# Band loads one slot later, bands used seven slots behind, and three-deep transposed buffers in a transformer layer on eight cores

## The chip, the cores and the metric

The kernel runs on the eight cores of one Trainium2 chip, all with the same program on different data, in one launch. No core sends anything to another. The metric is the device time of the slowest core in microseconds (us), as the median over runs. Engines are named PE (TensorE), DVE (VectorE), ACT (ScalarE), POOL (GpSimd) and SP (SyncE, which here only issues DMAs).

## The reference, cut to what matters

```python
x = x + attn(layernorm(x))       # x: (32, 256, 128) fp32, 16 heads of width 8
#  score = q.k / sqrt(8) + q.rel_emb_k[clip(k - q, -64, 64) + 64]
#  ctx   = softmax(score) @ v + sum_k p[q, k] * rel_emb_v[clip(k - q, -64, 64) + 64]
x = x + moe(layernorm(x))        # 8 experts, hidden 256, top 2
#  each expert: (silu(x @ w0) * (x @ w1)) @ wo, weighted by the softmax of the two best gate logits
```

Each core has four of the 32 sequences, called blocks b = 0 to 3. The relative part of the context needs, for every query, the 128 probabilities around its own position: a band that lies askew in the probability matrix.

## The kernel before, in words

**Slots.** Everything is written out by hand in slots, and each engine runs its own program through the same slots in order. Slot s of 0 to 63 handles one eighth of the queries (32) of eight heads of a block: eight slots make a unit u (half of a block's heads), sixteen make a block. `scores(s)` on PE writes logits into a pair of PSUM banks, `max_of(s)` on DVE takes the row maximum, `softmax(s)` on ACT writes the exponentials into `prob`, and one slot later (LT = 1) `transposes` on PE and `take_pT` on ACT put them transposed into `pT`. Up to slot 27 two pairs of banks take turns for logits; from slot 28 (FFN_SLOT) one pair serves alone, and the other belongs to the experts.

**The band.** SP stores the near columns of `prob` to a scratch tensor in memory (`store_p`, one DMA a slot) and reads the band back askew into `prel` (`load_prel`, four DMAs for a pair of slots). SP's queue is strict: `load_prel` for the pair that ends with slot t stands behind `store_p(t+1)`, and it waits until the stores of both slots have landed. Five slots behind (LB = 5) PE transposes the band (`band_transposes`, line 547) and DVE, or ACT from slot 28 on, takes it into `rT`. `context(hu)` on PE (lines 571 to 577) works on four slots at once from `pT`, `rT` and `pm`, which POOL makes with `mask_far`. It stands at slot LB + 4(hu + 1), straight after the scores.

**The one bank for the rest.** All small steps share the bank LX in a fixed order, given in half-slots hs (two a slot). Steps ahead of a block's attention have their place in PRE: SUMS (statistics), NORM, ROWS_T, PROJECT, HI and LO (q and k and their split into two parts), STACK0 to STACK3 and SPREAD0 to SPREAD3 (q and k spread out for the score matmuls), VALUES. FIRST overrides some of them for blocks 0 and 1. Steps behind the attention have theirs in POST, counted from the end of the block plus LB: CX, CN_T, OUT_PROJ, NORM_2, XS, GATE, and WEIGHTS (the gate weights, on DVE).

**Orders within a slot.** DVE runs `max_of`, then `take_context`, then `chain(2*slot)`, then the experts' work, `take_rT`, `chain(2*slot+1)`. Inside DVE's `chain(hs)` the order is gate_pair, gate_weights, lo_parts, `normalise`, sums, normalise_2, take_qk, take_values, `take_spread`. `normalise(b)` first waits for POOL's `rstd_1(b)`, which stands in POOL's program in the slot of SUMS behind `mask_far`. POOL also splits the expert weights (`split_weights`, slots 0 to 11) and builds `a2` (`build_a2`, four instructions of line 361, in the slot after each STACK). The scores of a unit's first slot ask for

```python
pe.wait_ge(s_a1, 2 * (u + 1))     # take_spread on DVE, both halves of the unit
pe.wait_ge(s_a2, 4 * NG * u)      # build_a2 on POOL
```

**Experts.** Each expert of each block is two halves. One half stands in each slot from slot 28 on for 48 slots, then two a slot for eight slots.

Of the kernel before, what the change touches and what calls it, by code (L numbers as in the profile page):

```python
# [23 lines left out]
P = 128  # L24
# [4 lines left out]
NC = S // P  # L29
# [15 lines left out]

LT, LB = 1, 5

PRE = {"SUMS": -38, "NORM": -34, "ROWS_T": -30, "PROJECT": -26, "HI": -24, "LO": -22, "STACK0": -14, "VALUES": -13,
       "STACK1": -8, "SPREAD0": -6, "SPREAD1": -4, "STACK2": -2, "STACK3": 0, "SPREAD2": 8, "SPREAD3": 10}
FIRST = {("SUMS", 1): 1, ("NORM", 1): 6, ("ROWS_T", 1): 14, ("PROJECT", 1): 16, ("HI", 1): 18, ("LO", 1): 20,  # L50
         ("VALUES", 1): 19, ("STACK0", 1): 22, ("VALUES", 0): 2, ("STACK2", 0): 0, ("STACK3", 0): 4}
POST = {"CX0": -6, "CX1": 2, "CN_T": 4, "OUT_PROJ": 6, "NORM_2": 9, "XS": 10, "GATE": 12, "GE": 14, "GATE_SUM": 15, "WEIGHTS": 16}
FAR_T, FAR_P = 6, 12
W_SLOT = {1: (0, 2), 0: (4, 1)}

FFN_SLOT = 28
FILL = [1] * 48 + [2] * 8
# [31 lines left out]
def layer_program(nc, x, w_qkv, small, sel_in, ek_win, pick_in, w0, w1, wo, out):  # L89
    ctx = ExitStack()  # L90
    with ctx:
# [48 lines left out]
        nmax = sb("nmax", [P, 2, NG])  # L140
        prob = sb("prob", [P, 2, UH, NG, S])
        prel = sb("prel", [P, UH, NG, P])
        pT = sb("pT", [P, 2, HU, NG, NC, GH, QS])
        rT = sb("rT", [P, 2, HU, NG * P])
        pm = sb("pm", [P, 2, 2, NG, GH, QS])
        cT = sb("cT", [P, 4, S])
# [20 lines left out]

        boot = prob[:, 1, :, :, :].rearrange("p n x k -> p (n x k)")
        stage = (ffn[:, :, :].rearrange("p j t -> p (j t)"), boot[:, UH * S:UH * S + NE * HID])
        sel_f = boot[:, 0:4 * P]  # L170
# [98 lines left out]
        def _(sp):  # L269
# [23 lines left out]
            def store_p(s):  # L293
                u, n = divmod(s, UH)
                sp.wait_ge(s_exp, NG * (s + 1))
                if u >= 1:
                    sp.wait_ge(s_pr[n // 2], u * 64)
                k0, k1, i0 = near(n)
                sp.dma_start(scr_cols(n, i0, k1 - k0), prob[:, u % 2, n, :, k0:k1]).then_inc(s_pw[n // 2], 16)

# [11 lines left out]
            for slot in range(SLOTS + 1):  # L312
                if slot < UH * NU:
                    store_p(slot)
                t = slot - 1
                if 0 <= t < UH * NU and t % 2 == 1:
                    load_prel(t // UH, t % UH - 1)
                for b in range(NB):
                    if slot == ACC_SLOT[NE * b + NE - 1] + 1:
                        sp.wait_ge(s_acc, NC * NE * (b + 1))  # L320
                        sp.dma_start(out_v[b], resid[:, b, :, :]).then_inc(s_out, 16)
# [3 lines left out]
        def _(gp_):  # L325
# [39 lines left out]
            def mask_far(t):  # L365
# [4 lines left out]
                gp_.wait_ge(s_pt, t + 1)  # L370
                if hu >= 2:
                    gp_.wait_ge(s_pv, hu - 1)
                if t == 2:
                    gp_.wait_ge(s_tri, 6)
                gp_.tensor_tensor(pm[:, hu % 2, i, :, :, :], pT[:, hu % 2, n % HU, :, c, :, :],  # L375
                                  tri[:, n - 2, :].unsqueeze(1).unsqueeze(1).to_broadcast([P, NG, GH, QS]),
# [56 lines left out]
        def _(pe):  # L433
# [93 lines left out]
            def transposes(t):  # L527
# [4 lines left out]
                for g2 in range(NG):  # L532
                    for kc in range(NC):
                        last = tr(PT[:, S * g2 + P * kc:S * g2 + P * kc + P], prob[:, v % 2, n, g2, P * kc:P * kc + P],  # L534
                                  ident)
# [192 lines left out]
        def _(act):  # L728
# [68 lines left out]
            def softmax(slot):  # L797
                u, n = divmod(slot, UH)
                act.wait_ge(s_mx, slot + 1)
                if u >= 2:  # L800
                    act.wait_ge(s_pt_ps, UH * (u - 2) + n + 1)
                    act.wait_ge(s_pw[n // 2], (u - 1) * 32)
                if slot == UH:
                    act.wait_ge(s_part, 2 * NE)
                    act.wait_ge(s_e[1], 8)
                    act.wait_ge(s_selr, NG + 1)
                for g2 in range(NG):
                    f(prob[:, u % 2, n, g2, :], logits(slot)[:, g2, 0:S], ACT.Exp,  # L808
                      bias=nmax[:, slot % 2, g2:g2 + 1], scale=1.0).then_inc(s_exp, 1)

            def take_pT(t):
                hu, hp = divmod(t, HU)
                act.wait_ge(s_pt_ps, t + 1)
                if hu >= 2:
                    act.wait_ge(s_pv, hu - 1)
                f(pT[:, hu % 2, hp, :, :, :, :].rearrange("p x c h q -> p (x c) h q"),  # L816
                  PT[:, :].rearrange("p (a q h) -> p a h q", a=NG * NC, h=GH), ACT.Copy).then_inc(s_pt, 1)

            def take_rT(t):
                hu, hp = divmod(t, HU)  # L820
                act.wait_ge(s_rt_ps, t + 1)
# [36 lines left out]
        def _(dve):  # L858
# [337 lines left out]
```

## Time and profile before

| what | value |
|---|---|
| median of 3 runs (lowest to highest) | 272.42 us (272.32 to 273.12) |
| the profiled execution | 272.51 us |
| its spans on the eight cores | 268.0 to 270.7 us |
| PE busy, slowest core (core 2) | 247.8 us (92%) |
| DVE, ACT, POOL busy | 176.2 (65%), 142.3 (53%), 89.0 us (33%) |
| DMA in flight, mean | 86 GB/s |

The span of a core runs from its first to its last instruction; the time is the whole device time, so the profiled execution has 1.8 us outside its longest span. Busy shares are averages over a stage without experts (slots 0 to 27, up to about 97 us), one with attention and experts together, and one with experts alone from about 221 us.

### The profile page before, as it was taken

What the parts mean: (1) busy time and instruction counts of PE and PEld (TensorE: products, weight loads), DVE (VectorE), ACT (ScalarE), POOL (GpSimd) and SP (SyncE); (2) the same over time, 40 slices, a digit from 0 to 9 for tenths busy, and PEclk for the clock granted to TensorE, in tenths of its full rate; (3) what the DMA queues carried; (4) which work ended last, traced back from release to release, by engine and by line L of the source; (5) the groups of instructions that cost most, each with busy time, mean ns of one, the idle gap of its engine ahead of it and who ended that gap; (6) DMA issues with size and microseconds to landing.
All of it is one profiled execution on the core that took longest, in us unless ns stands there. A gap on an engine that the chain in (4) does not pass through costs nothing.

```text
span 270.7 us, 8901 instructions; the slowest of 8 cores (268.0 to 270.7 us)
## 1 busy us (share of the span) xinstructions
PE 247.8 (92%) x3470; PEld 209.1 (77%) x3470; DVE 176.2 (65%) x422; ACT 142.3 (53%) x321; POOL 89.0 (33%) x159
## 2 busy tenths in 40 slices
PE   6759979998898898999999999999999999888993
PEld 2337657786677687888998898888988889877993
DVE  4977754575576679447674686365657555379883
ACT  1135654746456475756575757575757572322220
POOL 4506999698022344702123154311111210010000
PEclk9765888999999999999999999999999999999999
DMA  6993543543455454434353444444444442000000
GB/s 120 268 281 107 114 102 74 116 118 71 101 107 118 87 105 80 75 71 91 63 91 59 88 91 96 75 90 90 73 76 88 92 92 41 2 0 4 19 2 19
DMA packets 42473, 23.40 MB, mean 86 GB/s; under 512 B 8512, under 2 KB 41664, under 8 KB 42432
## 3 DMA queue, kind: packets, MB, share of 16 engines
q1 hardware_dynamic: 42432, 22.84, 39.8%
q8 instruction: 28, 0.46, 0.8%
q14 instruction: 13, 0.11, 0.3%
HBM read 13.19 MB, written 9.63 MB: 84 GB/s over the span
## 4 chain that ended last, share of the span: by engine, by line
PE 68%; DMA 11%; DVE 10%; SPq 4%; issue 4%; ACT 2%; DVEq 0%; ACTq 0%
PE o_b L612 11%; PE pt_b L534 7%; PE s_b L522 6%; DMA pscr<-prob 6%; PE h_b L598 5%; PE rt_b L571 5%; PE s_b L513 4%; DMA prel<-pscr 4%; PE h_b L600 4%; PE h_b L599 4%; PE rt_b L547 4%; SPq L309 4%; PE rt_b L574 2%; DVE nmax L961 2%; PE lx_b L465 2%
## 5 line engine op out<-in xcount | busy, mean ns | idle before, releaser
L961 DVE TENSOR_REDUCE nmax<-s_b 128x2 f32<-128x512 f32 x50 | 34.5, 689 | 41.7 <-PE s_b L522 41.6
L808 ACT ACTIVATE prob<-s_b,nmax 128x256 f32<-128x256 f32 x100 | 42.0, 471 | 35.5 <-DVE nmax L961 35.5
L375 POOL TENSOR_TENSOR pm<-pT,tri 128x256 f32<-128x256 f32 x32 | 23.4, 732 | 91.6 <-ACT pT L816 89.7
L816 ACT ACTIVATE pT<-pt_b 128x512 f32<-128x512 f32 x64 | 38.3, 599 | 12.6 <-PE pt_b L534 11.2
L534 PE MATMUL pt_b<-small_sb,prob 128*128 128x128 f32 x256 | 39.8, 280 | 0.0
L612 PE MATMUL o_b<-wo_sb,ffn 128*128 128x128 f32 x256 | 34.2, 276 | 3.5 <-DVE resid L1053 3.4
L361 POOL TENSOR_TENSOR a<-qk,head 128x256 fp32r<-128x256 f32 x56 | 32.6, 614 | 10.1 <-ACT qk L748 10.1
L612 PEld LDWEIGHTS o_b<-wo_sb,ffn 128*128 128x128 f32 x256 | 31.2, 191 | 4.5 <-DVE ffn L1042 3.7
L598 PE MATMUL h_b<-xw_hi,w_hi 128*128 128x256 f32 x100 | 31.8, 318 | 0.0
L534 PEld LDWEIGHTS pt_b<-small_sb,prob 128*128 128x128 f32 x256 | 31.1, 146 | 0.4 <-issue 0.2
L547 PE MATMUL rt_b<-small_sb,prel 128*128 128x128 f32 x128 | 25.2, 279 | 4.2 <-DMA prel<-pscr 3.5
L824 ACT ACTIVATE rT<-rt_b 128x256 f32<-128x256 f32 x41 | 15.7, 384 | 25.2 <-PE rt_b L547 25.2
L513 PE MATMUL s_b<-qk,a 128*128 128x256 f32 x100 | 24.8, 330 | 3.8 <-DVE qk L955 3.4
L600 PE MATMUL h_b<-xw_hi,w_lo 128*128 128x256 f32 x100 | 28.2, 282 | 0.0
L599 PE MATMUL h_b<-xw_lo,w_hi 128*128 128x256 f32 x100 | 28.0, 280 | 0.0
L522 PE MATMUL s_b<-ek,a 64*32 64x72 f32 (+15 forms) x800 | 23.3, 291 | 0.0
L571 PE MATMUL rt_b<-pT,val 128*32 128x128 f32 x512 | 20.4, 275 | 1.8 <-issue 1.0
L839 ACT ACTIVATE ffn<-h_b 128x512 f32<-128x512 f32 x25 | 15.0, 601 | 11.2 <-PE h_b L600 11.2
L547 PEld LDWEIGHTS rt_b<-small_sb,prel 128*128 128x128 f32 x128 | 15.4, 142 | 6.7 <-issue 5.6
L598 PEld LDWEIGHTS h_b<-xw_hi,w_hi 128*128 128x128 f32 x100 | 18.8, 188 | 2.2 <-issue 0.7
L1036 DVE SCALAR_TENSOR_TENSOR ffn<-ffn,h_b 128x512 f32<-128x512 f32 x25 | 17.0, 681 | 5.2 <-ACT ffn L839 5.2
L1053 DVE SCALAR_TENSOR_TENSOR resid<-o_b,wf,resid 128x128 f32<-128x128 f32 x64 | 19.3, 343 | 1.3 <-PE o_b L612 1.3
(157 smaller groups left out, 489.6 us busy)
## 6 DMA issues: line engine op xcount, KB each, us to landing
prel<-pscr SPq DMA_DIRECT2D x128, 64.0 KB, 2.9
pscr<-prob SPq DMA_DIRECT2D x32, 160.0 KB, 3.0
pscr<-prob SPq DMA_DIRECT2D x16, 128.0 KB, 3.1
pscr<-prob SPq DMA_DIRECT2D x16, 96.0 KB, 3.1
prob<-w SPq DMA_DIRECT2D x1, 1024.0 KB, 11.1
ffn<-w SPq DMA_DIRECT2D x1, 1024.0 KB, 13.5
resid<-x SPq DMA_DIRECT2D x4, 128.0 KB, 5.9
out<-resid SPq DMA_DIRECT2D x4, 128.0 KB, 2.5
```

Source lines behind the costliest of these rows:

```text
L513: mm(o[:, g2, 0:S], a2[:, u % 2, g2, QS * n:QS * n + QS, :].rearrange("p q h -> p (q h)"), qk[:, b % 2, 2 * half + g2, 1, :], start=True, ...
L522: last = mm(o[32 * i:32 * i + 32, g2, k0:k0 + width], a1[rows, u % 2, oct_, :, :].rearrange("p q h -> p (q h)"), ek[rows, c, j0:j0 + width ...
L534: last = tr(PT[:, S * g2 + P * kc:S * g2 + P * kc + P], prob[:, v % 2, n, g2, P * kc:P * kc + P], ident)
L547: last = tr(RT[:, P * g2:P * g2 + P], prel[:, n, g2, :], ident)
L571: mm(o_of(g2, m), val[:, b % 2, kc, UH * half + GH * g2 + m, :], pT[:, k, :, g2, kc, m, :], start=(kc == 0), stop=False)
L598: mm(o_m, w01_hi[:, i, e, cols], xw_hi[:, b % 2, :], start=True, stop=False)
L599: mm(o_m, w01_hi[:, i, e, cols], xw_lo[:, b % 2, :], start=False, stop=False)
L600: last = mm(o_m, w01_lo[:, i, e, cols], xw_hi[:, b % 2, :], start=False, stop=True)
L612: last = mm(OB[:, D * c:D * c + D], act_of[j % RING][:, S * m + P * c:S * m + P * c + P], wo_sb[:, e, m, :], start=(m == 0), stop=(m == NM ...
L808: f(prob[:, u % 2, n, g2, :], logits(slot)[:, g2, 0:S], ACT.Exp, bias=nmax[:, slot % 2, g2:g2 + 1], scale=1.0).then_inc(s_exp, 1)
L816: f(pT[:, hu % 2, hp, :, :, :, :].rearrange("p x c h q -> p (x c) h q"), PT[:, :].rearrange("p (a q h) -> p a h q", a=NG * NC, h=GH), ACT. ...
L961: V.tensor_reduce(nmax[:, slot % 2, :], logits(slot)[:, :, 0:S], AX.X, ALU.max, negate=True).then_inc(s_mx, 1)
```

## The change

The load of a pair's band stands behind the store of slot t+2 instead of t+1. Bands are used seven slots behind instead of five, and context and everything in POST move with them by two slots. As the transposed probabilities now live longer, `pT`, `rT` and `pm` become three deep, and `prob` shrinks to one unit so that it all fits; the weights that were staged in the second half of `prob` at the start are staged in `pT`. Experts start at slot 30. The places of PRE, FIRST and FAR_P in the shared bank are chosen anew.

```diff
-LT, LB = 1, 5
+LT, LB = 1, 7
+DEEP = 3
-PRE = {"SUMS": -38, "NORM": -34, "ROWS_T": -30, "PROJECT": -26, "HI": -24, "LO": -22, "STACK0": -14, "VALUES": -13,
-       "STACK1": -8, "SPREAD0": -6, "SPREAD1": -4, "STACK2": -2, "STACK3": 0, "SPREAD2": 8, "SPREAD3": 10}
+PRE = {"SUMS": -38, "NORM": -34, "ROWS_T": -30, "PROJECT": -28, "HI": -26, "LO": -24, "STACK0": -18, "STACK1": -10,
+       "VALUES": -9, "SPREAD0": -4, "SPREAD1": -2, "STACK2": 0, "STACK3": 6, "SPREAD2": 10, "SPREAD3": 12}
 FIRST = {("SUMS", 1): 1, ("NORM", 1): 6, ("ROWS_T", 1): 14, ("PROJECT", 1): 16, ("HI", 1): 18, ("LO", 1): 20,
-         ("VALUES", 1): 19, ("STACK0", 1): 22, ("VALUES", 0): 2, ("STACK2", 0): 0, ("STACK3", 0): 4}
+         ("VALUES", 1): 19, ("STACK0", 1): 22, ("STACK1", 1): 24, ("VALUES", 0): 2, ("STACK3", 0): 4}
 POST = {"CX0": -6, "CX1": 2, "CN_T": 4, "OUT_PROJ": 6, "NORM_2": 9, "XS": 10, "GATE": 12, "GE": 14, "GATE_SUM": 15, "WEIGHTS": 16}
-FAR_T, FAR_P = 6, 12
+FAR_T, FAR_P = 6, 13
-FFN_SLOT = 28
+FFN_SLOT = 30
...
-        prob = sb("prob", [P, 2, UH, NG, S])
+        prob = sb("prob", [P, UH, NG, S])
-        pT = sb("pT", [P, 2, HU, NG, NC, GH, QS])
-        rT = sb("rT", [P, 2, HU, NG * P])
-        pm = sb("pm", [P, 2, 2, NG, GH, QS])
+        pT = sb("pT", [P, DEEP, HU, NG, NC, GH, QS])
+        rT = sb("rT", [P, DEEP, HU, NG * P])
+        pm = sb("pm", [P, DEEP, 2, NG, GH, QS])
...
-        boot = prob[:, 1, :, :, :].rearrange("p n x k -> p (n x k)")
-        stage = (ffn[:, :, :].rearrange("p j t -> p (j t)"), boot[:, UH * S:UH * S + NE * HID])
+        boot = pT[:, 1].rearrange("p n x c h q -> p (n x c h q)")
+        stage = (ffn[:, :, :].rearrange("p j t -> p (j t)"), pT[:, 2].rearrange("p n x c h q -> p (n x c h q)"))
...
-                t = slot - 1
+                t = slot - 2
                 if 0 <= t < UH * NU and t % 2 == 1:
                     load_prel(t // UH, t % UH - 1)
...
             def softmax(slot):
-                if u >= 2:
-                    act.wait_ge(s_pt_ps, UH * (u - 2) + n + 1)
-                    act.wait_ge(s_pw[n // 2], (u - 1) * 32)
-                if slot == UH:
-                    act.wait_ge(s_part, 2 * NE)
-                    act.wait_ge(s_e[1], 8)
-                    act.wait_ge(s_selr, NG + 1)
+                if u >= 1:
+                    act.wait_ge(s_pt_ps, UH * (u - 1) + n + 1)
+                    act.wait_ge(s_pw[n // 2], u * 32)
...
             def take_pT(t):
+                if t == HU:
+                    act.wait_ge(s_e[1], 8)
+                    act.wait_ge(s_selr, NG + 1)
+                if t == 2 * HU:
+                    act.wait_ge(s_part, 2 * NE)
-                if hu >= 2:
-                    act.wait_ge(s_pv, hu - 1)
+                if hu >= DEEP:
+                    act.wait_ge(s_pv, hu - DEEP + 1)
```

The same step from `hu % 2` to `hu % DEEP`, with its wait, is made in `mask_far`, `context` and both `take_rT`.

## Rows read from the trace of the kernel before

**Rows 1.** Spans and mean granted TensorE clock of the cores.

```profile
core 1: 268.4 us, clock 1.000
core 2: 270.7 us, clock 0.962
...
core 7: 269.8 us, clock 0.962
```

**Rows 2.** Waits of PE, core 2, whole span: us in total, times, longest.

```profile
PE rt_b L547 <- DMA prel<-pscr: 3.5, 4, 2.0
```

**Rows 3.** The chain that ended last, core 2: start, us, what.

```profile
29.87 2.98 DMA pscr<-prob
...
34.99 3.19 DMA prel<-pscr
```

**Rows 4.** PE in order of time, core 2, slots 7 and 16.

```profile
38.32 0.41 PE L547 MATMUL rt_b<-small_sb,prel 128*128 128x128 f32 x2 [1.97 <-DMA prel<-pscr]
...
60.93 0.48 PE L513 MATMUL s_b<-qk,a 128*128 128x256 f32 x2
...
61.87 0.38 PE L465 MATMUL lx_b<-qk_hi,sel 32*128 32x256 f32 x1
...
62.53 0.44 PE L547 MATMUL rt_b<-small_sb,prel 128*128 128x128 f32 x2
62.81 0.60 PE L534 MATMUL pt_b<-small_sb,prob 128*128 128x128 f32 x4
```

**Rows 5.** POOL in order of time, core 2, slots 0 to 11.

```profile
22.43 0.22 POOL L335 TENSOR_SCALAR vare<-mv 128x2 f32<-128x2 f32 x1 [9.94 <-DVE mv L873]
...
48.84 1.05 POOL L385 TENSOR_TENSOR w_lo<-ffn,w_hi 128x256 fp32r<-128x256 f32 x1
52.16 0.72 POOL L375 TENSOR_TENSOR pm<-pT,tri 128x256 f32<-128x256 f32 x1 [2.27 <-ACT pT L816]
```

**Rows 6.** DVE in order of time, core 2, slots 14 and 15.

```profile
58.49 1.10 DVE L905 TENSOR_TENSOR a<-lx_b,oct 128x512 f32<-128x512 f32 x1
...
61.01 1.00 DVE L880 TENSOR_SCALAR xn<-resid,mv,rstd 128x128 f32<-128x128 f32 x2 [0.54 <-POOL rstd L337]
```

**Rows 7.** POOL in order of time, core 1, the mask of slot 11.

```profile
50.98 0.73 POOL L375 TENSOR_TENSOR pm<-pT,tri 128x256 f32<-128x256 f32 x1 [0.95 <-ACT pT L816]
```

**Rows 8.** PE in order of time, core 1, slots 7 and 16.

```profile
38.25 0.41 PE L547 MATMUL rt_b<-small_sb,prel 128*128 128x128 f32 x2 [2.68 <-DMA prel<-pscr]
...
60.18 0.48 PE L513 MATMUL s_b<-qk,a 128*128 128x256 f32 x2
```

**Rows 9.** DVE in order of time, core 2, slots 29 and 31.

```profile
98.72 0.69 DVE L961 TENSOR_REDUCE nmax<-s_b 128x2 f32<-128x512 f32 x1
99.33 0.47 DVE L1029 TENSOR_SCALAR wa<-small_sb,topf,gp 128x8 f32<-128x8 f32 x1
...
102.01 0.47 DVE L866 BATCH_NORM_STATS2 stat<-resid 128x6 f32<-128x128 f32 x2
...
107.32 0.59 DVE L880 TENSOR_SCALAR xn<-resid,mv,rstd 128x128 f32<-128x128 f32 x2
```

**Rows 10.** PE in order of time, core 2, slot 30.

```profile
102.22 0.48 PE L513 MATMUL s_b<-qk,a 128*128 128x256 f32 x2
...
103.79 0.39 PE L481 MATMUL lx_b<-qk_hi,sel 128*128 128x256 f32 x1 [0.75 <-DVE a L905]
```

**Rows 11.** Stages, core 7: PE, PEld, DVE, ACT, POOL busy, PEclk, DMA, GB/s.

```profile
60.00:64.00 4.00, 4.00 (x48) 2.99 (x36) 1.17 (x3) 1.93 (x4) 3.08 (x6) 0.50 0.55 103
```

**Rows 12.** Stages, core 5.

```profile
80.00:84.00 4.00, 4.00 (x35) 3.45 (x33) 1.96 (x5) 1.48 (x4) 0.00 (x0) 0.59 0.51 70
```

**Rows 13.** Stages, core 1.

```profile
40.00:44.00 4.00, 3.73 (x92) 3.07 (x90) 2.34 (x6) 2.65 (x6) 3.84 (x7) 1.00 0.66 106
```

**Rows 14.** PE in order of time, core 7, slot 16.

```profile
58.97 0.78 PE L513 MATMUL s_b<-qk,a 128*128 128x256 f32 x2
```

**Rows 15.** PE in order of time, core 2, context(15).

```profile
231.10 0.65 PE L571 MATMUL rt_b<-pT,val 128*32 128x128 f32 x16 [0.63 <-issue]
```

More of the change, by code:

```diff
@@ L298, in store_p @@
                 k0, k1, i0 = near(n)
-                sp.dma_start(scr_cols(n, i0, k1 - k0), prob[:, u % 2, n, :, k0:k1]).then_inc(s_pw[n // 2], 16)
+                sp.dma_start(scr_cols(n, i0, k1 - k0), prob[:, n, :, k0:k1]).then_inc(s_pw[n // 2], 16)
             def load_prel(v, n):
@@ L370, in mask_far @@
                 gp_.wait_ge(s_pt, t + 1)
-                if hu >= 2:
-                    gp_.wait_ge(s_pv, hu - 1)
+                if hu >= DEEP:
+                    gp_.wait_ge(s_pv, hu - DEEP + 1)
                 if t == 2:
                     gp_.wait_ge(s_tri, 6)
-                gp_.tensor_tensor(pm[:, hu % 2, i, :, :, :], pT[:, hu % 2, n % HU, :, c, :, :],
+                gp_.tensor_tensor(pm[:, hu % DEEP, i, :, :, :], pT[:, hu % DEEP, n % HU, :, c, :, :],
                                   tri[:, n - 2, :].unsqueeze(1).unsqueeze(1).to_broadcast([P, NG, GH, QS]),
@@ L533, in transposes @@
                     for kc in range(NC):
-                        last = tr(PT[:, S * g2 + P * kc:S * g2 + P * kc + P], prob[:, v % 2, n, g2, P * kc:P * kc + P],
+                        last = tr(PT[:, S * g2 + P * kc:S * g2 + P * kc + P], prob[:, n, g2, P * kc:P * kc + P],
                                   ident)
@@ L553, in context @@
                 b, half = divmod(v, UB)
-                k = hu % 2
+                k = hu % DEEP
                 pe.wait_ge(s_v, b + 1)
@@ L799, in softmax @@
                 act.wait_ge(s_mx, slot + 1)
-                if u >= 2:
-                    act.wait_ge(s_pt_ps, UH * (u - 2) + n + 1)
-                    act.wait_ge(s_pw[n // 2], (u - 1) * 32)
-                if slot == UH:
-                    act.wait_ge(s_part, 2 * NE)
-                    act.wait_ge(s_e[1], 8)
-                    act.wait_ge(s_selr, NG + 1)
+                if u >= 1:
+                    act.wait_ge(s_pt_ps, UH * (u - 1) + n + 1)
+                    act.wait_ge(s_pw[n // 2], u * 32)
                 for g2 in range(NG):
-                    f(prob[:, u % 2, n, g2, :], logits(slot)[:, g2, 0:S], ACT.Exp,
+                    f(prob[:, n, g2, :], logits(slot)[:, g2, 0:S], ACT.Exp,
                       bias=nmax[:, slot % 2, g2:g2 + 1], scale=1.0).then_inc(s_exp, 1)
@@ L813, in take_pT @@
                 act.wait_ge(s_pt_ps, t + 1)
-                if hu >= 2:
-                    act.wait_ge(s_pv, hu - 1)
-                f(pT[:, hu % 2, hp, :, :, :, :].rearrange("p x c h q -> p (x c) h q"),
+                if t == HU:
[3 more added lines that the diff above has]
+                    act.wait_ge(s_part, 2 * NE)
+                if hu >= DEEP:
+                    act.wait_ge(s_pv, hu - DEEP + 1)
+                f(pT[:, hu % DEEP, hp, :, :, :, :].rearrange("p x c h q -> p (x c) h q"),
                   PT[:, :].rearrange("p (a q h) -> p a h q", a=NG * NC, h=GH), ACT.Copy).then_inc(s_pt, 1)
@@ L821, in take_rT @@
                 act.wait_ge(s_rt_ps, t + 1)
-                if hu >= 2:
-                    act.wait_ge(s_pv, hu - 1)
-                f(rT[:, hu % 2, hp, :], RT[:, 0:S], ACT.Copy).then_inc(s_rt, 1)
+                if hu >= DEEP:
+                    act.wait_ge(s_pv, hu - DEEP + 1)
+                f(rT[:, hu % DEEP, hp, :], RT[:, 0:S], ACT.Copy).then_inc(s_rt, 1)
             def take_context(hu):
@@ L1058, in take_rT @@
                 dve.wait_ge(s_rt_ps, t + 1)
-                if hu >= 2:
-                    dve.wait_ge(s_pv, hu - 1)
-                V.tensor_copy(rT[:, hu % 2, hp, :], RT[:, 0:S]).then_inc(s_rt, 1)
+                if hu >= DEEP:
+                    dve.wait_ge(s_pv, hu - DEEP + 1)
+                V.tensor_copy(rT[:, hu % DEEP, hp, :], RT[:, 0:S]).then_inc(s_rt, 1)
             def take_context(hu):
```

## The prediction, as it was put on record before the change was run

> **What bounds the kernel now.** I read the spans of the cores first, then PE's waits, the chain that ended last, and the engines in order of time. The cores end between 268.0 and 270.7 us, and core 2 is the slowest [rows 1]. From about slot 28 on nothing is left to say: PE is busy all the time, every core runs the same stretch in the same time, and who ends last is settled before. So the place to look is the stage without experts, where PE waits most often for the band: 3.5 us in four waits on core 2 [rows 2]. The chain shows the trip: a store of 2.98 us, then a load of 3.19 us [rows 3], and at slot 7 PE stands 1.97 us for it [rows 4], on core 1 even 2.68 us [rows 8].
>
> The second limit of that stage is POOL. It starts on its splits at 22.43 us and has no gap until its last split before slot 11's mask ends at 48.84 + 1.05 = 49.89 us; the mask then starts at 52.16 us after a wait of 2.27 us for PE's pace [rows 5]. From that mask to the point where DVE can normalise block 2 it is busy without a gap, 61.01 - 52.16 = 8.85 us, and DVE there already waits 0.54 us for POOL's rstd [rows 5, 6]. On core 1 the mask had waited only 0.95 us [rows 7]. A faster PE therefore gains POOL at most 2.3 us on core 2 and 1.0 us on core 1 by slot 15.
>
> **The band trip.** Before, the last of the four loads lands 34.99 + 3.19 - 29.87 = 8.3 us after the exponentials of the pair are done [rows 3], and from there to the use some three and a half slots pass, at some 2.1 us each in this stage 7.4 us. After, the load stands two slots behind the store, so that the wait for the store overlaps with them, and five and a half slots pass, 11.5 us; of these the trip takes two slots (4.2 us), the four issues and the landing (about 5 us). Even with two microseconds of queueing more it lands ahead of its use. The band waits go, on all cores, and nothing else is issued in their place: the DMAs are the same in number, only in another order on SP. That alone would give core 2 its 3.5 us [rows 2].
>
> **What takes the place.** In the new places SPREAD1 of block 1 stands at half-slot 30, and NORM of block 2 stands there already. In DVE's chain `normalise` comes ahead of `take_spread`. Before, SPREAD1 stood at 28, a slot earlier, and its DVE part was long done at 58.49 us when DVE waited for POOL [rows 6]. Now the second half of `a1` for unit 2 is queued behind a wait for POOL's rstd, and scores(16) on PE wait for that `a1`. POOL's program up to that rstd is unchanged, instruction by instruction, so its end is bounded below: on core 2 61.01 - 2.27 = 58.74 us, on core 1 50.98 - 0.95 + 8.85 = 58.88 us [rows 5, 6, 7]. Then come the two instructions of `normalise` (1.00 us) and the spread (1.10 us) [rows 6]. So scores(16) can't start before 60.84 us on core 2 and 60.98 us on core 1, against 60.93 and 60.18 us before [rows 4, 8]. PE would be there some 3 us earlier: the waits of slots 7 to 15 are gone and two of its contexts and bands have moved later. It stands there instead. This is a wait in the place of the one removed, and on core 1 it is 0.8 us longer than what it replaces.
>
> **What is left behind scores(16).** On core 1, which has no late band wait and full clock throughout, it is 268.4 - 60.18 = 208.2 us [rows 1, 8]. To this the change adds work that was ahead of this point and is now behind it: STACK2 of block 1, 62.53 - 61.87 = 0.66 us by its like, and two bands of 62.81 - 62.53 = 0.28 us [rows 4]: 1.2 us. Behind the attention, context(14) no longer has transposes ahead of it that hide the copy of the last band; context(15) waits 0.63 us in that position [rows 15], and I take 0.4 (nothing to 0.63).
>
> A second meeting on DVE is at half-slot 62: the gate weights of block 0, NORM of block 3 and SPREAD1 of block 2 are all there, in this order, and scores(32) wait for the last. From the maximum on DVE needs 99.33 - 98.72 = 0.61 us, 102.01 - 99.33 = 2.68 us for the weights, 0.59 for normalise, and 1.10 for the spread: 5.0 us [rows 6, 9]. PE in the slot with the same work (slot 29) takes 102.22 - 98.72 = 3.5 us from the same point to the next scores [rows 9, 10]. So 1.5 us of wait, while the 0.75 us that the same weights cost at slot 30 before [rows 10] falls away: 0.7 us (0 to 1.5). The other blocks have no such triple. Two halves of experts that leave slots 28 and 29 are done in the tail; PE is busy in both, so that costs nothing; if those slots turn out bound by something else, up to 2 us.
>
> The deeper buffers and the wait on `prob` cost nothing: transposes and stores of the unit before are seven slots old. If that cover were gone, every slot of a unit would wait for PE, which the DVE and ACT spans would show at once.
>
> Sum of spans: core 1 60.98 + 208.2 + 1.2 + 0.4 + 0.7 = 271.5 us; core 2, with the same remainder, 271.3 us. That is 0.8 us above the 270.7 us of before.
>
> **The clock.** At the new wait PE idles about 3 us. What an idle PE costs beyond the idling is seen on three cores. Core 7 waited 1.32 us at 58 us, and its clock then stood at half (0.50) for 60 to 64 us and beyond [rows 11]; from its scores(16) to the end it needs 269.8 - 58.97 = 210.8 us, 2.6 more than core 1 [rows 1, 14]. On core 5 the clock stood at 0.59 in 80 to 84 us after a wait, worth 0.41 x 4 = 1.6 us [rows 12]. On core 1 the wait of 2.68 us was followed by full clock [rows 8, 13]. So a long wait costs 0 to 2.6 us more, and not on every core. As the slowest of eight counts and several would lie within 0.5 us of each other, I take one with the smaller loss, 1.7 us.
>
> The Trainium skill (TensorE: Matmul & The Clock Gate, HAM oscillation) puts the penalty of a throttled stretch at half its duration. By that rule core 7's stretch of 60 to 64 us costs 2.0 us and the sum would be 271.5 + 2.0 = 273.5 us of span. The trace agrees in size, with its 2.6 us over a longer stretch.
>
> **Forecast.** 271.5 + 1.7 = 273.2 us of span. The profiled execution had 272.51 - 270.7 = 1.8 us outside its span and lay 0.1 us above the median of the runs: 274.9 us. A difference of 0.3% (0.8 us) is about what a measurement of this kernel can tell from no change, so this is slower.
>
> **The rivals.**
> - *The clock holds* (as on core 1). The same queue, no loss: 271.5 + 1.7 = 273.2 us, on the border between no difference and slower. Chance 0.24. For it: one of the three waits compared was harmless. Against it: eight cores must all be spared.
> - *The band waits' gain is kept.* POOL's stretch or DVE's order does not decide, for instance because POOL's instructions run faster when DVE is less busy, and scores(16) start when PE arrives. Then core 2 keeps its 3.5 us and pays 0.4 and 0.7: 272.4 - 2.4 = 270.0 us, faster. It decides if POOL's rstd for block 2 comes over 2 us before 58.7 us. For it: PE's waits are what all views show. Against it: POOL had no gap in 27 us [rows 5]. Chance 0.20.
> - *Nothing moves.* The waits at slots 7 to 15 go and come back exactly at slot 16, the later terms are hidden by waits that PE has there anyway, and the clock balances: removed half-clock stretches on some cores against new ones on others. 272.4 us, chance 0.14.
> - The likeliest case, a new wait and a clock loss on one of the late cores, 274.1 to 276.5 us: chance 0.42.
>
> **Numbers.** Slower takes the likeliest case and 0.10 of the first rival: 0.52. Within 0.3%: 0.14 of the first rival and the third: 0.28. Faster: 0.20. The range reaches from 270.9 us (half of the second rival below) to 276.5 us.
>
> **What would show it.** In the profile after: band waits of PE (line 547 on the DMA) near zero; instead one wait of PE of 2 to 4 us before scores(16), put down to DVE line 905, with DVE's line 880 right before waiting for POOL's rstd; POOL without a gap from its first split to that rstd, ending near 58.7 us on core 2; a wait of 1 to 2 us before scores(32); a granted clock below 1 around 60 to 66 us on some cores; the context after the attention with one wait more. The prediction is wrong if scores(16) start before 60 us on the slowest cores, or if the stretch behind it is shorter than 209 us.

## The result, and the profile after

The changed kernel takes 276.59 us (median of 4 runs, 276.06 to 278.08), the kernel before beside it on the same chip 272.77 us (4 runs, 272.32 to 273.3): ratio 1.0148, 95% interval 1.0103 to 1.0193. It is slower, as forecast. The time lies 0.1 us above the range, and the slowing is 3.8 us where 2.5 us were forecast, about one and a half times the size. The kernel before measured 0.35 us more here than the 272.42 us that the forecast started from, so on which side of the range's end the time falls is chance; that the slowing is larger than forecast is not.

Spans and mean granted clocks of the changed kernel, answering to [rows 1]:

```profile
core 1: 271.1 us, clock 0.964
core 2: 273.7 us, clock 0.966
core 3: 275.0 us, clock 0.984
...
core 6: 270.5 us, clock 0.968
```

Waits of PE on core 3, the slowest (total, times, longest), answering to [rows 2]:

```profile
PE s_b L514 <- issue: 2.8, 1, 2.8
...
PE rt_b L572 <- issue: 1.7, 3, 0.6
...
PE lx_b L660 <- DVE a L907: 1.2, 1, 1.2
PE pt_b L535 <- ACT pT L818: 1.2, 4, 0.4
```

No wait for the band is left (lines have moved by one or two: the band's transposes are L548, the scores L514, the DVE spread L907, normalise L882). One wait of 2.8 us has come, and several small ones. The large one is before scores(16). PE, core 3, in order of time, answering to [rows 4, 8]:

```profile
58.31 0.60 PE L535 MATMUL pt_b<-small_sb,prob 128*128 128x128 f32 x4
61.68 0.77 PE L514 MATMUL s_b<-qk,a 128*128 128x256 f32 x2 [2.77 <-issue]
```

DVE, core 3, answering to [rows 6]:

```profile
57.53 0.42 DVE L1071 COPY cT<-rt_b 128x256 f32<-128x256 f32 x1 [1.42 <-PE rt_b L578]
59.50 0.99 DVE L882 TENSOR_SCALAR xn<-resid,mv,rstd 128x128 f32<-128x128 f32 x2 [1.54 <-POOL rstd L338]
60.41 1.05 DVE L907 TENSOR_TENSOR a<-lx_b,oct 128x512 f32<-128x512 f32 x1
```

POOL, core 3, answering to [rows 5]; between these two rows it has no gap:

```profile
23.02 0.22 POOL L336 TENSOR_SCALAR vare<-mv 128x2 f32<-128x2 f32 x1 [11.96 <-DVE mv L875]
...
58.74 0.72 POOL L338 TENSOR_TENSOR rstd<-vare,mhalf 128x2 f32<-128x2 f32 x1
```

Read from below: POOL ends rstd of block 2 at 59.46 us, DVE has stood 1.54 us for it, normalises, and only then does the spread of block 1 that scores(16) want; it ends at 61.46 us, and PE starts at 61.68. PE's row names no releaser ("issue"); the rows of DVE and POOL in time show who it was. The same wait is on all eight cores, 1.60 to 2.79 us, with DVE's wait for rstd of 0.37 to 1.56 us ahead of it and scores(16) at 58.91 to 61.74 us. That spread comes from where POOL begins: its `vare` row of block 1 (above at 23.02) starts at 20.27 to 23.15 us, rstd of block 2 ends 36.4 to 36.5 us later on every core, and scores(16) start 38.6 to 38.7 us later on every core. Absolute times of two profiles can differ by this start alone, so below they are also given as counted from it.

What it did to the clock, by stages (us, busy PE, PEld, DVE, ACT, POOL, then PEclk, DMA share, GB/s), core 3:

```profile
60.00:64.00 4.00, 2.32 (x22) 1.65 (x22) 2.41 (x5) 0.28 (x1) 0.88 (x2) 0.70 0.26 39
64.00:68.00 4.00, 4.00 (x32) 3.37 (x32) 1.43 (x3) 2.27 (x6) 2.33 (x4) 0.50 0.09 25
68.00:72.00 4.00, 3.92 (x61) 2.90 (x63) 2.30 (x6) 2.52 (x6) 0.00 (x0) 0.94 0.50 109
```

Of the changed kernel's later waits these two answer to [rows 10] (PE, core 3):

```profile
102.14 0.38 PE L482 MATMUL lx_b<-qk_hi,sel 128*128 128x256 f32 x1 [0.45 <-DVE lg L1007]
...
105.40 0.50 PE L514 MATMUL s_b<-qk,a 128*128 128x256 f32 x2 [0.59 <-ACT prob L805]
```

Straight after the wait at scores(16) PE has no gap, and runs for several us at 1.2 GHz. Seven cores show this; core 6, with a wait of 1.64 us, keeps a granted clock of 1.00. So core 6 is the measure of the stretch behind scores(16) without a clock loss. That stretch on core 6 after, and the one of core 1 before, which was the measure of the prediction [rows 8, 13]:

```profile
59.62:270.50 210.88, 198.48 (x2886) 174.59 (x2886) 134.05 (x334) 114.11 (x259) 46.87 (x75) 1.00 0.29 68
```

```profile
60.18:268.40 208.22, 197.08 (x2881) 173.66 (x2879) 135.03 (x334) 114.43 (x262) 46.99 (x77) 1.00 0.30 70
```

It has grown by 2.66 us: 1.40 us is work of PE that was ahead of this point (198.48 - 197.08), 1.26 us is waiting (12.40 against 11.14). On core 3 the same stretch takes 275.0 - 61.68 = 213.3 us, 2.4 more than on core 6: the clock. On the other six cores it takes 1.1 to 2.6 us more.

### The profile page after: what moved, and what is told of

Its sections match the earlier page's. It is cut to its first block, busy times and chain, and to the rows that moved or that the text cites. A ratio compares the mean times of both kernels' runs of the same rounds, so it can differ in the third digit from the quotient of the medians.

```text
span 275.0 us, 8899 instructions; the slowest of 8 cores (270.5 to 275.0 us)
## 1 busy us (share of the span) xinstructions
PE 249.8 (91%) x3470; PEld 210.6 (77%) x3470; DVE 174.1 (63%) x422; ACT 143.1 (52%) x321; POOL 89.6 (33%) x159
## 4 chain that ended last, share of the span: by engine, by line
PE 75%; DVE 11%; issue 6%; ACT 6%; DMA 1%; POOL 0%; DVEq 0%; ACTq 0%; POOLq 0%
PE o_b L613 10%; PE pt_b L535 9%; PE s_b L523 6%; PE rt_b L572 6%; PE s_b L514 5%; PE h_b L599 4%; PE rt_b L548 4%; PE h_b L601 4%; PE h_b L600 4%; DVE nmax L963 3%; PE rt_b L575 3%; ACT prob L805 2%; PE lx_b L466 2%; PE lx_b L670 1%; PE rt_b L578 1%
## 5 line engine op out<-in xcount | busy, mean ns | idle before, releaser
L963 DVE TENSOR_REDUCE nmax<-s_b 128x2 f32<-128x512 f32 x49 | 33.8, 690 | 47.9 <-PE s_b L523 47.8
L805 ACT ACTIVATE prob<-s_b,nmax 128x256 f32<-128x256 f32 x98 | 41.1, 471 | 40.5 <-DVE nmax L963 40.4
L535 PE MATMUL pt_b<-small_sb,prob 128*128 128x128 f32 x256 | 40.0, 280 | 1.4 <-ACT pT L818 1.2
L362 POOL TENSOR_TENSOR a<-qk,head 128x256 fp32r<-128x256 f32 x56 | 33.5, 628 | 18.2 <-ACT qk L749 18.2
L535 PEld LDWEIGHTS pt_b<-small_sb,prob 128*128 128x128 f32 x256 | 30.7, 145 | 2.9 <-issue 2.7
L514 PE MATMUL s_b<-qk,a 128*128 128x256 f32 x98 | 24.5, 332 | 6.4 <-issue 2.8
L548 PE MATMUL rt_b<-small_sb,prel 128*128 128x128 f32 x128 | 25.5, 282 | 0.4 <-DVE rT L1063 0.3
L572 PE MATMUL rt_b<-pT,val 128*32 128x128 f32 x512 | 20.4, 275 | 2.7 <-issue 1.7
L523 PE MATMUL s_b<-ek,a 64*32 64x144 f32 (+15 forms) x784 | 22.6, 288 | 0.0
L514 PEld LDWEIGHTS s_b<-qk,a 128*128 128x128 f32 x98 | 15.5, 199 | 8.3 <-issue 6.1
```

Of the source, the lines that this page charges most:

```text
L514: mm(o[:, g2, 0:S], a2[:, u % 2, g2, QS * n:QS * n + QS, :].rearrange("p q h -> p (q h)"), qk[:, b % 2, 2 * half + g2, 1, :], start=True, ...
L523: last = mm(o[32 * i:32 * i + 32, g2, k0:k0 + width], a1[rows, u % 2, oct_, :, :].rearrange("p q h -> p (q h)"), ek[rows, c, j0:j0 + width ...
L548: last = tr(RT[:, P * g2:P * g2 + P], prel[:, n, g2, :], ident)
L572: mm(o_of(g2, m), val[:, b % 2, kc, UH * half + GH * g2 + m, :], pT[:, k, :, g2, kc, m, :], start=(kc == 0), stop=False)
L805: f(prob[:, n, g2, :], logits(slot)[:, g2, 0:S], ACT.Exp, bias=nmax[:, slot % 2, g2:g2 + 1], scale=1.0).then_inc(s_exp, 1)
L963: V.tensor_reduce(nmax[:, slot % 2, :], logits(slot)[:, :, 0:S], AX.X, ALU.max, negate=True).then_inc(s_mx, 1)
```

## The experiments

Every ratio is to the kernel before on the same chip, five rounds, with a 95% interval. The kernel before had medians of 271.46 us (experiments 1 to 4), 271.21 us (5 to 8), 270.97 us (9 to 11) and 271.5 us (12). "After" is the changed kernel.

**1. Take NORM of block 2 out of the queue.** After, with

```diff
-         ("VALUES", 1): 19, ("STACK0", 1): 22, ("STACK1", 1): 24, ("VALUES", 0): 2, ("STACK3", 0): 4}
+         ("VALUES", 1): 19, ("STACK0", 1): 22, ("STACK1", 1): 24, ("VALUES", 0): 2, ("STACK3", 0): 4, ("NORM", 2): 31}
```

> The changed kernel with one step moved: NORM of block 2 stands at half-slot 31 instead of 30, so that on DVE the spread of unit 2 and the copy of a band no longer stand behind the wait for POOL's rstd. If that queueing is the cause: the wait of 2.8 us before scores(16) falls below 0.5 us (PE gets there near 59 us on core 3, a2 is ready near 58 us), the half clock behind it is gone on the cores that show it now, and the time falls by 2.8 + 1.7 to 2.8 us, from 276.6 to about 272 us. If the new wait only covers for something else behind it (POOL's a2, or the cores' pace in slots 16 to 31), scores(16) start no more than 1 us earlier and the time stays within 1 us of 276.6.

Measured: 272.4 us, ratio 1.0028 (0.9999 to 1.0056). Scores(16) at 57.1 to 59.3 us on the eight cores, 36.4 to 38.1 us behind POOL's start where the changed kernel had 38.6 to 38.7; POOL started at 20.4 to 22.0 us in this profile, so part of the earlier times is only the start. The slowest, on core 3:

```profile
59.25 0.47 PE L514 MATMUL s_b<-qk,a 128*128 128x256 f32 x2 [0.57 <-issue]
```

The granted clock is 1.00 on every core from 60 to 92 us. One step moved by one half-slot gives back 1.2% of the 1.5%. The queue is the cause. But parity is all it reaches; the band waits' gain doesn't show.

**2. Relieve POOL instead.** After, with POOL's splits of the experts' weights w0 from slot 16 on instead of slot 4 (the expectations of later runs call them the split of w_down's second share):

```diff
-W_SLOT = {1: (0, 2), 0: (4, 1)}
+W_SLOT = {1: (0, 2), 0: (16, 1)}
```

> The changed kernel with POOL relieved instead: the eight splits of w0 (16 instructions, about 9 us) stand in slots 16 to 23 instead of 4 to 11; DVE's order stays as the change has it. If POOL's lateness is what DVE waits for, normalise no longer waits (rstd is there before 56 us), scores(16) start when PE arrives, near 59 us, and the time is that of the run with NORM moved, about 272 us, within 0.5 us. If DVE's order costs by itself, 1 to 2 us of wait remain before scores(16), for the two normalise instructions and the spread.

Measured: 272.51 us, ratio 1.0025 (0.9993 to 1.0056); the wait before scores(16) is 0.70 to 0.77 us, the clock holds. DVE's order is untouched here: if POOL comes in time, the queue costs nothing. So it takes both, DVE's order and POOL's lateness.

**3. Keep the wait, fill it.** After, with PE doing multiplications of zeros while it waits (12 matmuls by the kernel's helper `keep_busy`, whose results nothing uses):

```diff
+                if slot == 2 * UH:
+                    keep_busy(12)
                 if slot < UH * NU:
                     scores(slot)
```

> The changed kernel with twelve matmuls on zeros put ahead of scores(16), so that PE has work in the wait (they compute nothing that is used). The wait for DVE stays: scores(16) start at the same 59 to 61.7 us as in the changed kernel. If the granted clock falls because PE idles there, it stays 1.00 in 60 to 72 us on all cores and the time falls by 1.1 to 2.8 us, to about 274.5 us. If the clock falls for another reason (load of all cores, chance), it falls in as many cores as before and the time is 276.6 us or more.

Measured: 273.96 us, ratio 1.0100 (1.0066 to 1.0135). PE, core 6, the slowest:

```profile
58.19 2.75 PE L619 MATMUL o_b<-zt 128*128 128x512 bf16 x12
60.59 0.59 PE L514 MATMUL s_b<-qk,a 128*128 128x256 f32 x2
```

and its core 3 behind it, where after had 0.70 and 0.50:

```profile
60.00:64.00 4.00, 3.91 (x66) 2.92 (x54) 2.23 (x4) 2.83 (x8) 1.69 (x3) 1.00 0.11 29
64.00:68.00 4.00, 3.84 (x88) 3.07 (x80) 2.59 (x5) 2.51 (x7) 0.63 (x2) 1.00 0.63 120
```

Scores(16) are as late (59.1 to 60.6 us, 38.7 us behind POOL's start on six cores), and the clock stays at 2.4 GHz from 56 to 76 us on all eight. Between 1.0148 and 1.0100 lies the clock, some 1.3 us, and between 1.0100 and 1.0028 the wait itself, some 2 us. Both are rough: the first two intervals overlap, and on cores 5 and 6, the two slowest of this profile, the filler outlasts the wait and starts scores(16) 0.6 us later still (39.2 and 39.3 us behind POOL's start). So the wait is worth somewhat less and the clock somewhat more. That the fill holds the clock, the profiles show without doubt.

**4. Make the queue in the kernel before.** Before, with one step moved from half-slot 28 to 30:

```diff
-         ("VALUES", 1): 19, ("STACK0", 1): 22, ("VALUES", 0): 2, ("STACK2", 0): 0, ("STACK3", 0): 4}
+         ("VALUES", 1): 19, ("STACK0", 1): 22, ("VALUES", 0): 2, ("STACK2", 0): 0, ("STACK3", 0): 4, ("SPREAD1", 1): 30}
```

> The kernel before with one step of the change: SPREAD1 of block 1 at half-slot 30 instead of 28, where NORM of block 2 stands. Everything else, the five slots of lag too, is as before. If the meeting with NORM is the cause, scores(16) start about 2.1 us after DVE can normalise, that is 1 to 2.5 us later than before on every core, and the time rises from 272.7 to 274 us or more. If the cause is the lag of seven slots or the deeper buffers, this kernel takes the time of before within 0.5 us.

Measured: 276.49 us, ratio 1.0184 (1.0142 to 1.0226), all of the slowing and more, without any other part of the change. It isn't a clean copy, though. PE, core 5, the slowest:

```profile
61.54 0.38 PE L481 MATMUL lx_b<-qk_hi,sel 128*128 128x256 f32 x1 [1.59 <-ACT qk L748]
...
63.59 0.47 PE L513 MATMUL s_b<-qk,a 128*128 128x256 f32 x2 [0.67 <-issue]
```

STACK2 stands at 30 too, and the spread waits 1.59 us for ACT to empty the bank; DVE's wait for rstd (0.83 us on that core) is only the second part. The clock stood at 0.50 from 64 to 68 us there. What it does show is how sensitive this one place is.

**5. The later bands without the new places.** After, with PRE, FIRST and FAR_P as before:

```diff
-PRE = {"SUMS": -38, "NORM": -34, "ROWS_T": -30, "PROJECT": -28, "HI": -26, "LO": -24, "STACK0": -18, "STACK1": -10,
-       "VALUES": -9, "SPREAD0": -4, "SPREAD1": -2, "STACK2": 0, "STACK3": 6, "SPREAD2": 10, "SPREAD3": 12}
+PRE = {"SUMS": -38, "NORM": -34, "ROWS_T": -30, "PROJECT": -26, "HI": -24, "LO": -22, "STACK0": -14, "VALUES": -13,
+       "STACK1": -8, "SPREAD0": -6, "SPREAD1": -4, "STACK2": -2, "STACK3": 0, "SPREAD2": 8, "SPREAD3": 10}
...
-FAR_T, FAR_P = 6, 13
+FAR_T, FAR_P = 6, 12
```

> The changed kernel with the bank's places as before (PRE, FIRST, FAR_P): the later load, the bands two slots later, the deeper buffers, the single prob and FFN_SLOT 30 stay. SPREAD1 of block 1 is back at half-slot 28, ahead of NORM of block 2 on DVE. My theory (the cost is the queue of SPREAD1 behind POOL's rstd, at half-slot 30): no wait of PE over 0.8 us before scores(16), which start between 57.5 and 59.5 us; the rest is some 210.1 us (210.8 as measured with NORM a half-slot later, less the 0.66 us of STACK2 that is ahead again), so the slowest span is 268 to 269.6 us, ratio to the kernel before 0.990 to 0.998. Rival (the later use, the deeper buffers or FFN_SLOT themselves cost time behind the attention): ratio 1.00 to 1.01 with the same scores(16). Rival (the load asked for later or the copies in one prob make waits): band or prob waits of PE over 1 us are back and the ratio is above 1.01.

Measured: 290.49 us, ratio 1.0718 (1.0675 to 1.0762).

**6. The new places without the later bands.** Before, with after's PRE, FIRST and FAR_P:

> The kernel before with the bank's new places alone (PRE, FIRST, FAR_P 13); loads, band lag, buffers and FFN_SLOT as before. My theory: both waits are there, the bands' up to slot 11 and then the queue behind rstd at scores(16), which start at 60.8 to 61.8 us as in the changed kernel whatever came before, since POOL's program bounds them; the rest is 208.2 + 0.66 for STACK2 and about 1 us of small waits, so a slowest span of 271.5 to 273.5 us, ratio 1.003 to 1.012, and less of a clock loss, since PE arrives at scores(16) later and waits under 1.5 us there. Rival (the new places cost nothing without the later bands, for PE is late enough): ratio 0.997 to 1.003. Rival (the places themselves, and not the length of the wait, cost the clock): 1.012 to 1.02.

Measured: 294.04 us, ratio 1.0857 (1.0828 to 1.0887). Both are far outside what was expected: the theories had at most 1.2%, and of the rivals only "above 1.01" covers a slowing of 7%, but with band or `prob` waits, which are not what the rows show. PE's waits, first of experiment 5, then of 6:

```profile
PE lx_b L670 <- DVE a L907: 3.6, 3, 1.2
...
PE lx_b L694 <- ACT qk L749: 3.2, 2, 1.6
PE lx_b L702 <- DVE a L907: 3.1, 2, 1.9
PE lx_b L678 <- ACT qk L749: 3.0, 2, 1.5
PE rt_b L548 <- DVE rT L1063: 2.5, 2, 1.7
```

```profile
PE lx_b L701 <- ACT qk L748: 3.7, 2, 2.1
...
PE lx_b L669 <- DVE a L905: 3.6, 3, 1.2
PE lx_b L677 <- ACT qk L748: 3.2, 2, 1.6
```

All but the last of experiment 5 are waits of the steps behind the attention for the bank `lx_b`, which another step still occupies: PE waits for a copy out of it. The reason stands in the code: a POST step's half-slot is worked out with LB in it, `2 * (UB * UH * (b + 1) + LB) + POST`, a PRE step's without. LB 7 shifts the context steps by four half-slots against the others. Each half of the change alone puts pairs of steps next to each other, with waits of up to 1.2 to 2.1 us. So the new places aren't one more idea beside the later bands, they are what makes them bearable, and neither can be priced by itself. The five rows of experiment 5 make 15.4 us of its some 19; how the rest divides I have not settled (its mean clocks are down to 0.94 to 0.96). Before scores(16), where no context step stands in the bank yet, experiment 5 had no wait, as expected, and was earlier than expected (55.2 to 57.5 us for 57.5 to 59.5). In 6 scores(16) waited 0.9 to 2.5 us, and on six cores DVE had waited 0.8 to 1.3 us for rstd before, so the queue behind rstd is there without the later bands.

**7. Both reliefs.** Experiments 1 and 2 together:

> The changed kernel with both edits together: NORM of block 2 at half-slot 31, and the split of w_down's second share moved on POOL from slots 4 on to slots 16 on. If the queue was the only thing that each removed, the second finds nothing left: ratio within 0.2% of either alone, 1.000 to 1.005, scores(16) at 57 to 59.3 us with a wait of 0.5 us or less. If POOL's stretch also slowed DVE's copies in slots 4 to 15, scores(16) start 0.5 to 1 us earlier than with one of them, and the ratio is 0.995 to 1.000.

Measured: 272.82 us, ratio 1.0054 (1.003 to 1.0078); the wait before scores(16) stays at 0.55 us. The ratio is 0.3% above either alone, with intervals that overlap: nothing is left for the second to remove. The 0.55 us I take for the spread's own way through DVE (1.05 us), which stands half a slot ahead of its use; no run moved only that.

**8. The experts later, in the kernel before:**

```diff
-FFN_SLOT = 28
+FFN_SLOT = 30
```

> The kernel before with FFN_SLOT 30 in place of 28, nothing else: two halves of experts leave slots 28 and 29 and are done in the tail. My term for this was nothing: ratio 0.998 to 1.002. Rival (slots 28 and 29 are bound by ACT, DVE or POOL, so that they keep their length without the two halves, while the tail grows by them): PE waits of 1 to 2 us in 94 to 103 us and a ratio of 1.004 to 1.008.

Measured: 274.69 us, ratio 1.0128 (1.0098 to 1.0157). The forecast's "nothing" is refuted for this kernel. PE, core 6, where [rows 10] had 0.75 us:

```profile
103.11 0.47 PE L481 MATMUL lx_b<-qk_hi,sel 128*128 128x256 f32 x1 [2.72 <-DVE a L905]
```

The two halves had covered 2.0 us of DVE's queue. Without them PE stands for all of it: 2.71 to 2.73 us on each of the eight cores, where the kernel before had 0.73 to 0.76. The clock falls here too on six of them (0.67 in 104 to 108 us on this core), while cores 2 and 5 stay at 1.00 behind the same wait.

**9. Block 0 and 1 as before, the later blocks as after.** After, with (FIRST's last line, and FAR_P)

```diff
-         ("VALUES", 1): 19, ("STACK0", 1): 22, ("STACK1", 1): 24, ("VALUES", 0): 2, ("STACK3", 0): 4}
+         ("VALUES", 1): 19, ("STACK0", 1): 22, ("STACK1", 1): 24, ("VALUES", 0): 2, ("STACK3", 0): 4,
+         ("SPREAD2", 0): 8, ("SPREAD3", 0): 10, ("SPREAD0", 1): 26, ("SPREAD1", 1): 28}
-FAR_T, FAR_P = 6, 13
+FAR_T, FAR_P = 6, 12
```

> The changed kernel with the places of the first sixteen slots as before and those of all later blocks as changed: SPREAD2 and SPREAD3 of block 0 at half-slots 8 and 10, SPREAD0 and SPREAD1 of block 1 at 26 and 28, FAR_P 12. No step of a context stage stands in the bank before half-slot 36, so that nothing meets there. My theory (the changed kernel loses by a queue at one place, and by a remainder that grew from 208.2 to 210.8 us): scores(16) start between 55.5 and 58.2 us without a wait over 0.3 us, as in the kernel with all places of before; behind it are 210.8 us, no clock loss; slowest span 267.5 to 269 us, ratio 0.989 to 0.998. Rival (POOL or DVE bounds the stage up to slot 16 whatever the places): scores(16) at 58.5 us or later, ratio 1.000 to 1.006. Rival (meetings in the bank cost at every place that moves, as in the two kernels with one half of the change): ratio above 1.01 with PE waits of 1 to 2 us for copies out of the bank.

Measured: 272.98 us, ratio 1.0069 (1.0043 to 1.0094). Scores(16) came at 55.2 to 57.7 us, as expected, and it won nothing: the stretch behind them grew to 213.9 us on the slowest core, 7 (212.4 to 214.6 on the eight). Core 7, DVE and then PE:

```profile
58.76 0.99 DVE L883 TENSOR_SCALAR xn<-resid,mv,rstd 128x128 f32<-128x128 f32 x2 [2.13 <-POOL rstd L339]
59.68 0.41 DVE L1064 COPY rT<-rt_b 128x256 f32<-128x256 f32 x1
60.01 0.68 DVE L964 TENSOR_REDUCE nmax<-s_b 128x2 f32<-128x512 f32 x1
```

```profile
57.56 0.48 PE L515 MATMUL s_b<-qk,a 128*128 128x256 f32 x2
...
60.14 0.44 PE L549 MATMUL rt_b<-small_sb,prel 128*128 128x128 f32 x2 [1.11 <-DVE rT L1064]
```

The spread is no longer behind rstd, but everything else of DVE is: a band's copy and the maximum of scores(16). PE now waits one slot later, for the copy. This wait and one of 0.47 us at 62.10 us make 1.6 of the 3.1 us by which the stretch grew over 210.8; the rest I have not followed. My theory had the queue at the wrong item. The limit is POOL's rstd, here at some 59 us; what is queued behind DVE's wait decides where PE feels it, and how much.

**10. The load one slot earlier again.** Experiment 1 with

```diff
-                t = slot - 2
+                t = slot - 1
```

> The changed kernel with NORM of block 2 at half-slot 31 and with the band loads one slot behind their store, as before, instead of two. My account (the band's trip of some 8.3 us fits in five and a half slots whichever slot the load is asked in): no wait of PE for the band, ratio as with NORM alone, 1.000 to 1.006, within 0.2% of it. Rival (SP stands at the load's wait for its store, later stores come late, and prob, now one unit deep, is not free for the next unit): waits of ACT for the store of prob show, and the ratio is 1.008 or more. Rival (the later load itself costs): ratio 0.995 to 0.998.

Measured: 271.84 us, ratio 1.0032 (1.0006 to 1.0058), against 1.0028 of experiment 1: which slot the load is asked in makes no difference that can be told once the bands are used seven slots behind. No core has a wait of PE for the band.

**11. The kernel before with both reliefs:**

> The kernel before with both of the edits that took the queue out of the changed one: NORM of block 2 at half-slot 31 and the split of w_down's second share from slot 16 on. If the band waits bound it, as I said: ratio 0.996 to 1.001, band waits of PE unchanged (2 to 4 us in sum). If POOL's stretch bound the kernel before as well: scores(16) start 1 to 2 us earlier and the ratio is 0.990 to 0.996.

Measured: 270.95 us, ratio 0.9978 (0.9945 to 1.0012): no difference that can be told. The band waits are still there, 1.2 to 3.4 us a core. Its scores(16) came at up to 59.5 us, no later than those of experiment 1 (59.3 us): up to there the later bands with the new places had gained next to nothing.

**12. Experiment 9 with the late split of experiment 2.**

> The changed kernel with the first sixteen slots' places as before and the split of w_down's second share on POOL moved from slots 4 on to slots 16 on. In the kernel with those places alone scores(16) came at 55.2 to 57.7 us, but DVE then stood 2.13 us for POOL's rstd (58.73 us), with the next copy of a band and the maximum of scores(16) behind it, and PE lost the lead by slot 18. My theory (POOL's program up to rstd bounds whatever is queued behind it on DVE, and not the place of SPREAD1): DVE's wait for rstd falls below 1 us, PE's wait for DVE's rT near 60 us (1.11 us) goes, scores(16) start at 55.5 to 58 us and the rest is 210.8 to 211.5 us; slowest span 267.5 to 269.5 us, ratio 0.991 to 0.998. Rival (an earlier PE meets some other limit, ACT's or DVE's copies): span 269.5 us or more, ratio 1.000 to 1.006, as the others.

Measured: 269.67 us, ratio 0.9943 (0.9917 to 0.9968), the first version that beats both kernels. POOL and DVE, core 3:

```profile
47.17 0.73 POOL L377 TENSOR_TENSOR pm<-pT,tri 128x256 f32<-128x256 f32 x1 [6.82 <-ACT pT L819]
...
54.12 0.72 POOL L339 TENSOR_TENSOR rstd<-vare,mhalf 128x2 f32<-128x2 f32 x1
```

```profile
56.30 0.60 DVE L883 TENSOR_SCALAR xn<-resid,mv,rstd 128x128 f32<-128x128 f32 x2
```

POOL now has a gap of 6.82 us, rstd is there 1.5 us before DVE asks, scores(16) start at 55.1 to 57.3 us, and behind them stand 210.6 to 210.7 us on seven cores (212.3 on core 5). The spans are 265.8 to 267.9 us. Here the removed band waits can show, at last. How much of the 0.6% is theirs stays open: the kernel before with its own reliefs (experiment 11) has 0.9978, with an interval that overlaps this one and profiled spans of 265.9 to 267.9 us. It is also the condition that the second rival named, rstd over 2 us before 58.7 us (here 54.84). In the changed kernel rstd ended at 56.7 to 59.5 us; where it came early POOL had only started early, and DVE waited for it on every core.

## Why the prediction was right in direction and short in size

- **The band waits go.** Right, on all cores, and without a like wait in their place on the DMA. That the later load alone does not matter (experiment 10) was not foreseen; the two slots between use and exponentials do it all.
- **A queue behind POOL's rstd at scores(16).** Right in place, order and cause, shown by experiments 1 and 2 from its two ends. On core 3 scores(16) come at 61.68 us where the bound was 60.98: POOL had started 0.6 us later there (23.02 against 22.43 us [rows 5]), and the bound hung on that start. This is a term mis-sized by 0.7 us. "Can't start before" was too strong for the same reason: on core 1 they came at 59.08 us, 1.9 us ahead of its bound, as POOL had started at 20.43 us. Counted from POOL's start the step is right on all eight cores, 38.6 to 38.7 us. Where POOL starts, nothing in the prediction forecasts, and no run here was made to show.
- **What is left behind scores(16).** 208.2 + 1.2 + 0.4 + 0.7 = 210.5 us were forecast, 210.9 us measured without a clock loss, but the parts differ. Moved work is 1.4 us for 1.2. The context after the attention waits once more, by 0.6 us for 0.4, and the 0.7 us of the next item did not come.
- **The stall of 0.7 us before scores(32).** Wrong: PE does not wait there. On core 3 the gate weights take DVE from 106.94 to 107.93 us, 1.0 us where [rows 9] had led to 2.68; those rows were read beside a busy POOL (last section). In their place small waits came: 0.56 us near 78 us, and in slots 28 to 31 0.45, 0.35 and 0.59 us where [rows 10] had one of 0.75.
- **Experts that leave slots 28 and 29 cost nothing.** Wrong as a rule (experiment 8: 1.3% by itself); in the changed kernel the small waits just named are all that is seen of it. That other work fills those slots there is what I take from this; no run separates it.
- **The clock.** Right in kind, 1.7 us forecast, 2.4 us on the slowest core, and on seven cores of eight instead of on some. The 1.7 was chosen as the smaller loss of a few cores, and the rival that the clock holds had 0.24; with waits of 2.8 us on five cores it was not near. The Trainium skill (TensorE: Matmul & The Clock Gate, HAM oscillation) counts half of a throttled stretch as lost, which for core 3's rows from 60 to 72 us gives 3.4 us as an estimate; the trace gives 2.4 us. The trace shows why less: the clock was at 1.00 through the wait (58 to 61.5 us) and at half from about 61.6 to 68.3 us, and in that stretch the two matmuls of L514 took 0.77 us where core 6 took 0.47, so 1.6 times and not twice. From scores(16) to the next PROJECT (L456) core 3 needs 7.45 us and core 6 4.93, 2.5 us more: the loss is in this stretch.
- **The sum.** 0.7 (POOL's start) + 0.4 (remainder) + 0.7 (clock) = 1.8 us: 273.2 us of span became 275.0. The two wrong terms, the stall before scores(32) and the experts' nothing, lie inside the remainder and nearly cancel there, which is luck. The step that failed is the size of three terms, all short: POOL's start, the remainder, and above all the clock, 2.4 us for 1.7, where the prediction took the smaller loss of the cores it had compared although the slowest core counts.

**Where the gain of the band waits went.** Compare experiment 1 with experiment 11, both without the queue: scores(16) at 59.3 and 59.5 us, the rest 210.8 and 208.4 us. Ahead of scores(16) the changed kernel has lost the bands' waits and 1.2 us of work, and has in their place 1.2 us for the step FAR_P, which stands at half-slot 13 right behind a spread in the bank (L660 after), 0.5 us at a context, two of 0.4 us at L535, and 0.55 us at scores(16) itself. Behind it stand the moved work and the small waits. In experiment 12 scores(16) come 34.7 to 36.3 us behind POOL's start, against 36.4 to 38.1 in experiment 1: the first group can be had back, and experiment 9 shows that the places alone don't do it, POOL must be relieved too.

## What to carry to other kernels

- A wait that an engine no longer has brings it earlier to the next thing that it needs. Before removing a wait, find the engine with no gap at all in that stage (here POOL for 36 us) and follow its last product; a step's place matters by who stands behind that product. Moving one victim's place gave most of the loss back (experiment 1), but moving the places of the first slots only carried the wait to the next victim (experiment 9); what beat the kernel before was places and the late engine's work moved together (experiment 12).
- Work on the bounding engine can be the cover of another engine's queue. "PE is busy in both places" is not a price of nothing: ask what runs beside the moved work.
- A bound that is added up from one engine's start is as sure as that start. Read the start on every core before calling it a bound.
- Where half of the schedule's places hang on a constant and half don't, a change of the constant is a new schedule. Test the combination; the halves alone say nothing.

## What the runs showed of the hardware that was not expected

**Small DVE instructions beside POOL.** Four small DVE instructions on 128x8 tiles took 0.47, 0.66, 0.66 and 0.66 us beside POOL and 0.28 us each where POOL was idle for all but the first. Kernel before, core 2, DVE and POOL:

```profile
100.29 0.66 DVE L1029 TENSOR_SCALAR wa<-small_sb,topf,gp 128x8 f32<-128x8 f32 x1
```

```profile
99.73 2.33 POOL L361 TENSOR_TENSOR a<-qk,head 128x256 fp32r<-128x256 f32 x4
```

and after, core 3, where POOL is idle from 104.5 to 106.28 us and then has one mask until 107.01:

```profile
107.14 0.28 DVE L1031 TENSOR_SCALAR wb<-small_sb,topf,gp 128x8 f32<-128x8 f32 x1
```

POOL's four take 2.33 / 4 = 0.58 us each and DVE's last three started at 99.72, 100.29 and 100.86 us, every 0.57 us, one for each of POOL's. The Trainium skill (SBUF — State Buffer, Who interferes with whom) says that a `tensor_scalar` in a two-port mode and a GpSimd instruction shut each other out for a whole instruction; the trace agrees with that, though no row shows which mode DVE was in and no run here moved only that.

**The clock.** In the changed kernel it fell to 1.2 GHz after waits of 1.60 us (core 7) and of 2.23 to 2.79 us (six cores) before scores(16), not after one of 1.64 us (core 6), and not where the wait was filled (experiment 3), nor after waits of up to 0.77 us there (experiments 1 and 2). The length of the wait alone does not settle it: the clock held behind 2.68 us on core 1 of the kernel before [rows 8, 13] and behind 2.72 us on two cores of experiment 8. It fell not in the wait but with the work behind it: on core 3 it was 1.00 until 61.5 us and 0.50 from 62 us on, where PE had started again at 61.68; on core 7 PE started at 61.40 us, and the clock was 1.00 until 63 us.
